# Attention scores leave the PSUM ring by a two-input programmed operation instead of a scaled eviction with running minimum

## The edit

In front of each one VectorE increments a semaphore, `s_dg`, and the wait for the scores stands before that increment. The column of zeros is filled once. In the last stage the declaration of one semaphore moves, and it is cleared where the stage begins.

```diff
+        zero = sb("zero", [P, 1], F32, xs)
...
+        s_dg = sem("eviction_may_begin", xs)
...
                     dve.wait_ge(s_m, scored(u, j))
-                    nc.vector.tensor_scalar(score[t % 2][:, at:at + width * BANK], slot(t, j)[:, 0:width * BANK],
-                                            step[b][:, t:t + 1], None, ALU.mult, ALU.min,
-                                            accum_out=m_part[t % 2][:, j:j + 1]).then_inc(s_mu, 1)
+                    dve.sem_inc(s_dg, 1)
+                    nc.vector.tensor_tensor_reduce(score[t % 2][:, at:at + width * BANK], slot(t, j)[:, 0:width * BANK],
+                                                   zero[:].to_broadcast([P, width * BANK]), step[b][:, t:t + 1], 3.0e38,
+                                                   ALU.add, ALU.min, m_part[t % 2][:, j:j + 1]).then_inc(s_mu, 1)
...
                 dve.wait_ge(s_st, 1)
+                nc.vector.memset(zero[:], 0.0).then_inc(s_dg, 1)
+                dve.wait_ge(s_dg, 1)
...
-        s_out = sem("output_stored", mo)
         for i in range(2):
             sem(f"kept_for_software_queue{i}", mo)
+        s_out = sem("output_stored", mo)
...
+                sp.sem_clear(s_out)
```

## The computation

```python
q = _fq_sym(q * scale, axis=-1)          # x = round(x / s) * s, s = max|x| / 127
k = _fq_sym(k, axis=-1)
v = _fq_sym(v, axis=2)
attn = jnp.einsum('bhqd,bhkd->bhqk', q, k)
attn = jax.nn.softmax(attn.astype(jnp.float32), axis=-1)
attn = _fq_unsigned(attn, axis=-1)       # integers 0 to 255 per row
out = jnp.einsum('bhqk,bhkd->bhqd', attn, v)
```

## The kernel as it stood

| | before |
|---|---|
| time, median of 3 runs | 6005.62 us (5996.2 to 6013.94) |
| the profiled execution: its own time, its span | 5989.42 us, 5987.6 us |
| VectorE busy | 5458.4 us (91%) |
| ScalarE busy | 4786.4 us (80%) |
| GpSimd busy | 4741.8 us (79%) |
| TensorE busy | 4167.8 us (70%) |
| granted TensorE clock, mean | 0.97 |

### Profiler output for the unedited kernel

The page is one execution under the profiler, slowest core; times in us unless marked ns, Lnnn a source line. Parts: engine busy times, 40 slices in busy tenths (PEclk is TensorE's granted clock), DMA queues, the critical chain, the costliest instruction groups (busy, mean ns, idle before and its releaser), DMA issues. The chain is left out here.

```text
span 5987.6 us, 141205 instructions
## 1 busy us (share of the span) xinstructions
PE 4167.8 (70%) x48324; PEld 2004.7 (33%) x49040; DVE 5458.4 (91%) x7655; ACT 4786.4 (80%) x6737; POOL 4741.8 (79%) x3414
## 2 busy tenths in 40 slices
PE   7656666666666666666666666666666666579898
PEld 3422222222222222222222222222222222346665
DVE  8889999999999999999999999999999999665444
ACT  5459999999899989989998899989999999646321
POOL 4558888888888888888888898888888888545351
PEclk9889999999999999999999999999999999889899
DMA  4167777777777777777777777777777777530243
GB/s 127 58 130 142 141 141 145 142 142 139 141 143 141 140 142 142 142 139 144 143 142 137 157 143 142 141 140 142 142 141 145 142 141 141 123 73 0 63 148 104
DMA packets 2282498, 783.42 MB, mean 131 GB/s; under 512 B 2189505, under 2 KB 2255908, under 8 KB 2276071
## 3 DMA queue, kind: packets, MB, share of 16 engines
q1 hardware_dynamic: 2239943, 604.79, 49.0%
q0 software_dynamic: 42272, 175.98, 15.6%
HBM read 187.41 MB, written 56.17 MB: 41 GB/s over the span
## 5 line engine op out<-in xcount | busy, mean ns | idle before, releaser
L918 DVE TENSOR_SCALAR_CACHE_REDUCE scores<-ring,step 128x2048 f32<-128x2048 f32 (+2 forms) x2560 | 4780.7, 1918 | 47.6 <-PE ring L845 35.5
L977 ACT ACTIVATE n_op<-scores,bias 128x2048 uint8<-128x2048 f32 x2048 | 4076.0, 1997 | 289.9 <-DVE m_rest L925 289.8
L793 POOL CAST nT<-pairs 128x2048 f16<-128x2048 uint8 x2048 | 3795.7, 1893 | 506.4 <-DMA pairs<-n_op 488.7
L845 PE MATMUL ring<-x_all,q_op 128*128 128x512 bf16 x7746 | 2149.8, 385 | 703.9 <-DVE scores L918 631.1
L845 PEld LDWEIGHTS ring<-x_all,q_op 128*128 128x128 bf16 x8192 | 683.2, 98 | 1856.2 <-DVE scores L918 1181.0
L842 PE MATMUL ring<-x_all,q_op 128*128 128x512 bf16 x1793 | 572.1, 389 | 778.6 <-DVE scores L918 747.6
L857 PE MATMUL pO<-nT,v_op 128*32 128x128 f16 x32768 | 659.7, 223 | 135.4 <-ACT att_g L995 109.4
L857 PEld LDWEIGHTS pO<-nT,v_op 128*32 128x32 f16 x32768 | 482.2, 98 | 585.1 <-issue 514.7
L842 PEld LDWEIGHTS ring<-x_all,q_op 128*128 128x128 bf16 x2048 | 116.8, 97 | 1001.6 <-DVE scores L918 983.6
L977 ACT ACTIVATION_READ_ACCUMULATOR n_op<-scores,bias 128x1 f32 x2048 | 395.1, 193 | 0.0
L1001 ACT COPY oT<-pO 128x512 f32<-128x512 f32 x128 | 75.0, 586 | 218.6 <-PE pO L857 218.6
(11 more groups left out here) (233 smaller groups left out, 3416.5 us busy)
## 6 DMA issues: line engine op xcount, KB each, us to landing
x_all<-keys_transposed POOLq DMA_DIRECT2D x128, 768.0 KB, 8.7
v_st<-value_integers POOLq DMA_DIRECT2D x128, 256.0 KB, 3.5
pairs<-n_op SPq DMA_TRANSPOSE x2048, 2.7
keys_transposed<-kT_s POOLq DMA_DIRECT2D x32, 384.0 KB, 3.3
xs<-expert_slots_in SPq DMA_DIRECT2D x78, 128.5 KB, 2.1
expert_slots_in<-zero_row SPq DMA_DIRECT2D x6, 1664.0 KB, 17.8
cT<-in_ctx_T SPq DMA_DIRECT2D x32, 256.0 KB, 2.6
z_all<-expert_outputs SPq DMA_DIRECT2D x4, 2048.0 KB, 11.7
```

Of the source, the lines that this page charges most:

```text
L793: nc.gpsimd.tensor_copy(nT[par][:, j * EK:(j + 1) * EK, :].rearrange("p (a c) b -> p a c b", c=2), src).then_inc(s_un, 1)
L845: mm = nc.tensor.matmul(slot(t, j)[:, n * BANK:(n + 1) * BANK], q_op[b][:, t * P:(t + 1) * P], k_op[b][:, at + n * BANK:at + (n + 1) * BAN ...
L918: nc.vector.tensor_scalar(score[t % 2][:, at:at + width * BANK], slot(t, j)[:, 0:width * BANK], step[b][:, t:t + 1], None, ALU.mult, ALU.m ...
L977: nc.scalar.activation(n_op[par][:, j * EW:(j + 1) * EW], score[par][:, j * EW:(j + 1) * EW], ACT.Exp, bias=bias[par][:], scale=-1.0, accu ...
```

## Timing with the edit

Change in run time: +0.92%.

The kernel became slower: 6057.66 us (median of 4 runs, 6045.08 to 6064.36) against 6000.91 us of the kernel before (median of 4), a ratio of 1.0092 with a 95% interval of 1.0064 to 1.0120. The profiled execution took 6045.08 us (span 6043.4 us), 55.7 us more than the one before.

The account below looks back on a forecast made before the run. The prediction took VectorE to bound the kernel where the change acts. Two-input operation 1.14 us plus accumulator read 0.07 us equals the old 1.21 us, so zero change: 6005 us, 8 chances in 10 between 5830 and 6160.

Parts of the forecast that it names:

- likeliest time: Whole kernel: no change, 6005 us, 8 chances in 10 between 5830 and 6160; within 0.3%, chance 0.35.
- slower end: Whole kernel: slower by over 0.3%, chance 0.36; strongest way 6185 us, by an uncovered start or end of the programmed operation.
- VectorE bounds this stage, so what an eviction gains or loses goes into the time: Scaled evictions on VectorE: 4780.7 us of work, 47.6 us idle in front; a gain or loss counts nearly whole, 2560 times.
- A second input doesn't halve the rate, and a separate accumulator read stays, so an eviction costs what it did: 128x1024 evictions: 1.14 us for two inputs plus 0.07 us for the accumulator read is 1.21 us, as before; sum zero.
- The extra increment and the seed of the minimum hide behind evictions of 1.2 to 2.3 us: VectorE's evictions: the extra semaphore increment and the seed of the minimum should add nothing, hidden behind evictions of 1.2 to 2.3 us.
- At worst the programmed operation pays a start or an end of its own that nothing covers, 0.07 us in each of 2560 evictions, and the time is 6185 us: Every eviction: an uncovered start or end as large as the accumulator read, 6185 us; slower by over 0.3% had chance 0.36.

Follow-up runs that it names:

- the kernel with neither of the two parts: Kernel before plus the column of zeros, new semaphore, one fill with its wait, and moved clear; scaled eviction without increment: 6010.86 us, ratio 1.0014.

## Review

### Why the prediction was wrong

The prediction's likeliest time was no change, 6005 us; measured was 6057.66 us, slower by 0.92%. It gave a slower end 36 chances in 100, but for another reason than the one found. Its steps, one by one:

- *VectorE bounds this stage, so what an eviction gains or loses goes into the time.* Right. All idle time in front of evictions, counted from the moment VectorE is free for the next one, grew from 49.3 to 104.3 us, by 55.0 us, and the two profiled executions differ by 55.7 us. In the seven other kernels that were run the two differences, each against the kernel before, agree within 4 us as well.
- *A second input doesn't halve the rate, and a separate accumulator read stays, so an eviction costs what it did.* Right. 128x2048 took 2348 ns after 2347, 128x1024 1274 after 1273, and each of the 2560 evictions has its read of 83 ns. The Trainium skill (VectorE: DVE Perf Modes, section "Two Vector instructions with no wait between them") says that an operation that also writes out its accumulator is two instructions; the trace agrees, with 2560 rows of either.
- *The extra increment and the seed of the minimum hide behind evictions of 1.2 to 2.3 us.* This step failed. It holds for most evictions, but the increment stands behind the wait for the scores, and with that the wait is no longer on the eviction but on an instruction in front of it. That hides only if the scores come early enough. A unit (one head, 128 queries) is evicted in five pieces. In front of the first, four-bank piece of every second unit the scores come 1.18 us after the start of the two-bank eviction before, and VectorE is free at 1.20 to 1.21 us: a margin of 0.02 to 0.03 us. There the scaled eviction, with the wait on itself, starts most often at 1.21 to 1.22 us. Behind an increment that carries the wait it starts at 1.35 us, the programmed operation behind such an increment at 1.37 us.
- *At worst the programmed operation pays a start or an end of its own that nothing covers, 0.07 us in each of 2560 evictions, and the time is 6185 us.* A start that nothing covers is paid, but not this one. The programmed operation itself starts only about 0.02 us later than the scaled eviction behind the same kind of wait. The whole late start is 0.15 us, most of it from the wait on an instruction of its own, and it is paid at some 255 places and not at 2560.

The main cause of the slower time is this late start at one place in every second unit. Gaps of at most 0.4 us there add up to 14.3 us before and 43.8 us after: 29.5 of the 55 us. With the scaled eviction put back and the increment left in front of it, the late start is there and the time is 6036.69 us against 6007.24 us of the kernel before. With only the column of zeros, the new semaphore and the moved clear, neither the late start nor a measurable loss is there: 6010.86 us against 6002.55 us (ratio 1.0014, interval 0.9996 to 1.0032). That the place matters, and not the number of increments, was run too: the increment at that place alone, 256 times, took 6045.99 us, no less than the 6036.69 us of the increment in front of all 2560.

The programmed operation without the increment took 6021.65 us against 6007.24 us, and it too starts late, at 1.32 to 1.36 us. That is not the operation's own doing in the main: for this run VectorE's loop was written out, and the wait for the scores then stood on an instruction of its own at all 255 places. The kernel before shows the price of that with the scaled eviction, in its written-out first and last groups: at 63 of its 255 places the wait stands on such an instruction, and in 58 of them the eviction starts at 1.30 to 1.34 us. What the programmed operation would cost with the wait on itself was not run. Its 0.02 us at 255 places are some 5 us by this estimate, less than the 21 us between the 6036.69 us of the increment alone and the 6057.66 us of both; where the rest of these comes from stays open.

The other 25.5 of the 55 us are mostly longer waits, and of these less is settled. One of them after, in the timeline (an idle time before an instruction and its releaser in brackets):

```profile
3530.84 12.91 POOL L795 CAST nT<-pairs 128x2048 f16<-128x2048 uint8 x7 [10.35 <-DMA pairs<-n_op]
3532.78 1.04 PE L859 MATMUL pO<-nT,v_op 128*32 128x128 f16 x32 [5.17 <-POOL nT L795]
...
3535.84 1.28 DVE L921 CUSTOM_DVE_ANT_0 scores<-ring,zero,step 128x1024 f32<-128x1024 f32 x1 [5.01 <-PE ring L847]
```

The busy time in three stretches around it (stretch, length; busy us of PE, PEld, DVE, ACT, POOL; then granted clock, DMA share, GB/s):

```profile
3520.00:3530.60 10.60, 4.80 (x49) 1.70 (x48) 10.52 (x13) 7.99 (x16) 0.49 (x1) 0.97 0.99 67
3530.60:3533.00 2.40, 0.22 (x12) 0.22 (x16) 0.23 (x3) 0.00 (x0) 2.16 (x2) 0.50 1.04 235
3533.00:3536.50 3.50, 3.50 (x68) 1.76 (x60) 0.66 (x1) 0.00 (x0) 3.50 (x3) 0.50 0.79 178
```

GpSimd stood idle for 10.35 us until a transpose by DMA came in, and TensorE behind it; TensorE went on at half its clock (0.50, its level of 1.2 GHz) after 5.17 us of idling, and VectorE waited 5.01 us for scores. Such waits are in every trace, the one before included. Gaps over 0.4 us, counted from 400 us on: 27 with 26.4 us before, 37 with 42.0 us in the kernel with neither of the two parts (which took as long as before), 42 with 55.5 us after. So part of their growth between two single traces is chance. That the increment at one place brought 39 us, with 26 us of idling at that place, speaks for a share that follows from the late start; how large it is stays open. A pair of runs with other piece sizes was to tell, but it moved the late scores to another piece and made both kernels slower (6067.31 us without the change, 6103.54 us with it).

### What to carry to other kernels

Behind an engine that looks saturated, look for the waits that are met only just in time: here 0.02 to 0.03 us of margin at one place of ten made at least half of a loss of 0.9%. The kernel before already showed it: 63 of the 90 gaps that it had at this place lie where the wait for the scores stands on an instruction of its own. A wait moved from the work it guards to an instruction in front cost nothing here where the data were early, and about 0.1 us each time where they came last, so count the late places, not the instructions. Look in the trace where a wait stands, in a control run too: writing out a loop moved it here unasked. A change of sizes that widened one margin took it from another: count each piece's matmuls against the eviction that has to cover them.

### What the runs showed of the hardware

- An eviction whose wait is met last starts at different distances behind TensorE's modelled end (1.18 us at the place in question): the scaled eviction with the wait on itself about 0.04 us; behind a wait on an instruction of its own 0.13 or 0.16 us, and the programmed operation 0.15 or 0.18 us; behind an increment that carries the wait the scaled eviction 0.16 to 0.18 us and the programmed operation 0.18 to 0.19 us; where a wait instruction and an increment both stand in front, 0.27 to 0.28 us and 0.29 to 0.30 us (what is commonest in each kernel).
- The increment itself lasts 21 ns in its record, but the eviction behind it starts more than 0.1 us after it.
- The programmed operation with two inputs, one in PSUM and one a broadcast column in SBUF, streams as fast as the scaled eviction with one input (2348 and 2347 ns for 128x2048 f32). GpSimd's casts beside it took 1890 ns, as before (1893 ns).
